# GpSimd issues x's stores and moves from the first convolution on, and seven smoothing pieces are split into high and low parts

### What does this kernel compute?

```python
# layer 0: smoothing, then 4 nearest neighbours, then a convolution with both
z = leaky_relu(lap_mul(A, x) @ W1 + b1, 0.1)      # lap_mul: d[:, None] * (A @ (d[:, None] * x)), d = 1/sqrt(row sums)
S = exp(-sqrt(max(d2(z), 0) + 1e-10) / 2); S = S where rank < 4 else 0
x = layernorm(x + lap_mul(S + A, x) @ W2 + b2)
# layer 1: two convolutions
x = layernorm(x + relu(A @ (relu(A @ (x @ W1) + b1) @ W2) + b2))
# layer 2: hyperbolic convolution: A @ (gamma * XW) over A @ (gamma - 1), tanh, artanh, row norms
x = layernorm(x + hyperbolic(x, A, W))
# layer 3: normalised adjacency
x = layernorm(x + (s[:, None] * (A + I) * s[None, :]) @ (x @ W3))
```

### What does the change do?

Two parts. Seven pieces of panel 3 in the first pass (quarters 2 and 3 without their first piece), which were multiplied whole, are split; ScalarE and VectorE get their `high` and `low` work, and the row sums of panel 3 are read one piece earlier. From GCN1 on, the moves and stores of x, which ScalarE issued among its finishing steps, are issued by GpSimd in a loop of its own; it waits for the DMAs of a panel and then raises the semaphores that ScalarE's DMAs raised.

```diff
-SPLIT = [m for m in range(len(SMOOTHED)) if m >= len(EARLY) and m - len(EARLY) not in WHOLE_LATE]
+SPLIT_EARLY = [STREAMED_AS[NTH_LOAD[at_piece]] for at_piece in pieces_of(3, 2, 3)][1:]
+SPLIT = SPLIT_EARLY + [m for m in range(len(SMOOTHED)) if m >= len(EARLY) and m - len(EARLY) not in WHOLE_LATE]
...
 # GpSimd, after its gathers
+            def store_x(s, p, dst):
+                pool.wait_ge(flag(f"y_up{s}"), KT * (p + 1))
+                pool.dma_start(dst[place(s, p)], t2[:, :]).then_inc(out_x, 16)
+            def move_x(s, block, src):
+                pool.dma_start(xf[BUF[s]][:, block * KT:(block + 1) * KT, :], rows(src[:, :])).then_inc(out_x, 16)
+            for p in range(PANELS):
+                pool.wait_ge(flag("gcn1_x"), p + 1)
+                move_x(GCN2, place(GCN1, p), t2)
+                pool.wait_ge(out_x, 16 * (p + 1))
+                pool.sem_inc(x_moved[GCN2], 16)
...
+            for p in range(PANELS):
+                store_x(HYPER, p, x_dram[NORMED])
+                pool.wait_ge(flag(f"new_x{HYPER}"), p + 1)
+                move_x(NORMED, place(HYPER, p), t0)
+                pool.wait_ge(out_x, 16 * (3 * PANELS + 2 * (p + 1)))
+                pool.sem_inc(x_moved[NORMED], 16)
+                pool.sem_inc(x_stored[HYPER], 16)
+            for p in range(PANELS):
+                store_x(NORMED, p, out)
+                pool.wait_ge(out_x, 16 * (5 * PANELS + p + 1))
+                pool.sem_inc(x_stored[NORMED], 16)
...
 # ScalarE, HYPER's finishing steps (those of GCN1, GCN2 and NORMED lose theirs likewise)
-                    if q == 11:
-                        store_x(s, p)
-                        act.wait_ge(flag(f"new_x{s}"), p + 1)
-                        move_x(NORMED, place(s, p), t0)
...
 # ScalarE, first pass
                 finish(SUMS, p, 0)
+                if p == PANELS - 1:
+                    for m in SPLIT_EARLY[:HI - 1]:
+                        high_early(m)
                 finish(SUMS, p, 1)
                 finish(SUMS, p, 3)
+            for m in SPLIT_EARLY[HI - 1:]:
+                high_early(m)
...
 # VectorE, first pass
-                        LAST_SUMMED[3]: ((3, 5), (3, 0), (3, 2), (3, 3))}
+                        LAST_SUMMED[3]: ((3, 5),)}
...
+            low_late(SPLIT_EARLY[0])
+            finish(SUMS, 3, 0)
+            finish(SUMS, 3, 2)
+            for m in SPLIT_EARLY[1:HI - 1]:
+                low_late(m)
+            finish(SUMS, 3, 3)
+            for m in SPLIT_EARLY[HI - 1:]:
+                low_late(m)
...
 # TensorE, first pass
-            multiply(3, 2, 0, 2)
+            multiply(3, 2, 0, 1)
             read_sums(3)
-            multiply(3, 2, 2)
+            multiply(3, 2, 1)
             multiply(3, 3)
```

More of the change, by code:

```diff
@@ L93 @@
     KNN: {"pe": {4: (4,), 5: (6,)}, "act": {0: (0,), 5: (5,), 7: (9, 10)}, "dve": {0: (0, 1, 2, 3), 6: (8,), 7: (9, 10)}},
-    GCN2: {"pe": {1: (2,), 5: (6,), 6: (8,)}, "act": {0: (0, 1, 5), 6: (6, 7, 8), 7: (9,), 8: (10, 11), 9: (12, 13)},
+    GCN2: {"pe": {1: (2,), 5: (6,), 6: (8,)}, "act": {0: (0, 1, 5), 6: (6, 7, 8), 7: (9,), 8: (10, 11), 9: (12,)},
            "dve": {0: (4, 5), 6: (6, 7), 7: (9, 10), 8: (11,), 9: (12, 13)}},
-    HYPER: {"pe": {1: (2,), 5: (6,)}, "act": {0: (0, 1, 4, 5, 6), 6: (7,), 7: (8,), 8: (9, 10, 11)},
+    HYPER: {"pe": {1: (2,), 5: (6,)}, "act": {0: (0, 1, 4, 5, 6), 6: (7,), 7: (8,), 8: (9, 10)},
             "dve": {0: (4, 5, 6), 6: (7,), 7: (8,), 8: (9, 10, 11)}},
@@ L488, in _ @@
                         ).then_inc(gathers[n], 16)
+            out_x = flag("out_x")
+            def store_x(s, p, dst):
[9 more added lines that the diff above has]
+            for p in range(PANELS):
+                store_x(GCN2, p, x_dram[HYPER])
+                pool.wait_ge(flag("gcn2_g"), p + 1)
+                pool.wait_ge(flag(f"new_x{GCN2}"), p + 1)
+                move_x(HYPER, place(GCN2, p), t1)
+                pool.wait_ge(out_x, 16 * (PANELS + 2 * (p + 1)))
+                pool.sem_inc(x_moved[HYPER], 16)
+                pool.sem_inc(x_stored[GCN2], 16)
+            for p in range(PANELS):
[5 more added lines that the diff above has]
+                pool.sem_inc(x_stored[HYPER], 16)
+            for p in range(PANELS):
+                store_x(NORMED, p, out)
+                pool.wait_ge(out_x, 16 * (5 * PANELS + p + 1))
+                pool.sem_inc(x_stored[NORMED], 16)
         @block.scalar
@@ L518, in high_early @@
                 act.wait_ge(held_free, len(HELD))
-                if m >= len(EARLY) + HI:
+                if m >= STREAMED_AS[HELD[-1]] + 1 + HI:
                     act.wait_ge(raw_free, released(SMOOTHED[m - HI][0]))
@@ L531, in store_x @@
                 act.wait_ge(flag(f"y_up{s}"), KT * (p + 1))
-                dst = out if s == NORMED else x_dram[{KNN: GCN2, GCN2: HYPER, HYPER: NORMED}[s]]
-                act.dma_start(dst[bass.ds(place(s, p), 1)].rearrange("o p n -> (o p) n"), t2[:, :]).then_inc(x_stored[s], 16)
+                act.dma_start(x_dram[GCN2][bass.ds(place(s, p), 1)].rearrange("o p n -> (o p) n"), t2[:, :])\
+                   .then_inc(x_stored[s], 16)
             def move_x(s, block, src):
@@ L608, in finish @@
                         act.activation(t2[:, :], e1, ACT.Copy).then_inc(flag("gcn1_x"), 1)
-                        act.wait_ge(flag("gcn1_x"), p + 1)
-                        move_x(GCN2, place(s, p), t2)
                 if s == GCN2:
@@ L639, in finish @@
                         act.activation(c[:, 5, :], c[:, 5, :], ACT.Tanh).then_inc(flag("gcn2_tanh"), 1)
-                    if q == 13:
-                        act.wait_ge(flag("gcn2_g"), p + 1)
-                        act.wait_ge(flag(f"new_x{s}"), p + 1)
-                        move_x(HYPER, place(s, p), t1)
                 if s == HYPER:
@@ L680, in finish @@
                         root(s, p)
-                    if q == 9:
-                        store_x(s, p)
             def root(s, p):
```

### Where does the old version spend its time?

One profiled execution on the slowest core, in us unless ns is written; L12 is line 12 of the kernel. 1 busy time (PEld: TensorE's weight loads), 2 busy tenths in 40 slices (PEclk: granted clock), 3 DMA queues, 4 the chain that ended last, 5 costly groups with the idle time before them and its releaser, 6 DMA issues.

```text
span 1604.2 us, 17649 instructions
## 1 busy us (share of the span) xinstructions
PE 1481.4 (92%) x5928; PEld 1028.8 (64%) x5928; DVE 1211.2 (76%) x1520; ACT 740.1 (46%) x564; POOL 293.3 (18%) x326
## 2 busy tenths in 40 slices
PE   0658999989999998999999999999999999999996
PEld 0324456756666655555768888877777677767775
DVE  6888747848999985554977786787867888787776
ACT  0000026636656652221447665666646657354443
POOL 0000000016656627777600000000000000000000
PEclk9979999999999999999999999999999999999999
DMA  9997787748898889899789996999979898699992
GB/s 381 421 414 284 282 281 274 290 195 325 335 357 332 360 325 368 326 376 381 264 333 366 373 369 260 391 356 353 373 278 366 333 347 352 255 365 356 347 370 89
DMA packets 84566, 529.60 MB, mean 330 GB/s; under 512 B 12513, under 2 KB 17633, under 8 KB 29857
## 3 DMA queue, kind: packets, MB, share of 16 engines
q1 hardware_dynamic: 61488, 480.28, 76.8%
q10 hardware_dynamic: 14960, 36.18, 6.0%
q0 software_dynamic: 8064, 12.47, 2.6%
HBM read 440.80 MB, written 75.50 MB: 322 GB/s over the span
## 4 chain that ended last, share of the span: by engine, by line
PE 47%; DVE 8%; issue 4%; ACT 2%; POOL 1%; DMA 1%; DVEq 0%; ACTq 0%
PE ps L1247 22%; PE ps L1253 11%; PE ps L1238 10%; DVE low L775 3%; PE ps L1200 2%; ACT high L512 2%; POOL gathered L485 1%; PE ps L1219 1%; DVE t L802 1%; DMA xh<-t 1%; DVE stats L788 1%; PE ps L1205 0%; DVE t L923 0%; PE ps L1194 0%; PE ps L1343 0%
## 5 line engine op out<-in xcount | busy, mean ns | idle before, releaser
L775 DVE TENSOR_TENSOR low<-raw,high 128x2048 fp32r<-128x2048 f32 x225 | 505.7, 2289 | 141.7 <-ACT high L512 139.1
L512 ACT ACTIVATE high<-raw 128x2048 fp32r<-128x2048 f32 x225 | 422.7, 1909 | 131.9 <-PE ps L1253 61.2
L1247 PE MATMUL ps<-high,xh 128*128 128x512 f32 x964 | 309.8, 403 | 4.6 <-ACT high L512 3.7
L1247 PE MATMUL ps<-high,xl 128*128 128x512 f32 x964 | 297.7, 390 | 0.0
L1238 PE MATMUL ps<-raw,xh 128*128 128x512 f32 x632 | 278.6, 595 | 1.1 <-ACT scores L717 1.1
L1253 PE MATMUL ps<-low,xh 128*128 128x512 f32 x964 | 260.4, 392 | 15.3 <-DVE low L775 15.3
L1253 PEld LDWEIGHTS ps<-low,xh 128*128 128x128 f32 x964 | 180.6, 188 | 57.5 <-DVE low L775 20.6
L1247 PEld LDWEIGHTS ps<-high,xh 128*128 128x128 f32 x964 | 179.1, 188 | 54.0 <-issue 13.2
L1238 PEld LDWEIGHTS ps<-raw,xh 128*128 128x128 f32 x632 | 120.1, 191 | 138.2 <-issue 134.6
L1247 PEld LDWEIGHTS ps<-high,xl 128*128 128x128 f32 x964 | 181.0, 188 | 38.2
L717 ACT ACTIVATE scores<-ps 128x1024 f32<-128x1024 f32 x128 | 128.8, 1025 | 84.1 <-PE ps L1424 68.4
(11 more groups left out here) (192 smaller groups left out, 1266.2 us busy)
## 6 DMA issues: line engine op xcount, KB each, us to landing
raw<-at SPq DMA_DIRECT2D x388, 1024.0 KB, 6.2
score_rows<-scores SPq DMA_DIRECT2D x31, 2048.0 KB, 6.6
xh<-t ACTq DMA_DIRECT2D x24, 512.0 KB, 8.2
raw_held<-at SPq DMA_DIRECT2D x8, 1024.0 KB, 13.1
xr<-x_in ACTq DMA_DIRECT2D x12, 512.0 KB, 8.5
x_after<-t ACTq DMA_DIRECT2D x12, 512.0 KB, 6.8
xr<-x_after ACTq DMA_DIRECT2D x12, 512.0 KB, 6.8
scaled_rows<-t ACTq DMA_DIRECT2D x4, 512.0 KB, 7.9
```

What stands on the lines that cost most here:

```text
L512: act.activation(high[:, q % HI], raw[:, slot_of(s, q)], ACT.Copy).then_inc(hi_ready, 1)
L775: TT(low[:, slot], raw[:, slot], high[:, q % HI].bitcast(F32), ALU.subtract).then_inc(lo_ready, 1)
L1247: mm(acc(p, i * BANK, BANK), x_part[:, at_tile + j, :], chunk(high[:, q % HI, j], i), start=(q, j) == (0, 0) and x_part is xh[b], stop=False)
```

### What were the times without the change?

| what | value |
|---|---|
| time, median of 3 runs | 1606.69 us (1606.58 to 1606.7) |
| the profiled execution: its own time | 1606.02 us |
| the profiled execution: span | 1604.2 us |
| PE busy | 1481.4 us (92%) |
| DVE busy | 1211.2 us (76%) |
| ACT busy | 740.1 us (46%) |
| POOL busy (its last instruction falls in the KNN stage) | 293.3 us (18%) |
| moves into xh issued by ACT, us from issue to landing | median 8.2 |
| the last store of `out` is issued at | 1601.18 us |

### Faster or slower?

The kernel needs nearly the same time, 0.32% more.

The change made the kernel slower: 1611.73 us (median of 10 runs, 1608.49 to 1613.84) against 1606.7 us (10 runs), ratio 1.0032, 95% interval 1.0021 to 1.0042. Timed once more beside the experiments it took 1609.23 us against 1607.45 us, ratio 1.0010 (0.9997 to 1.0024), an interval that just includes no change.

A forecast was written before the change was run, and what follows sets the result against it. TensorE, busy 92% of the span, was taken to bound the kernel. Split -2.5 us, GpSimd issuing -2 us, border and last store +1.5 us: -3 us, so 1603.6 us, range 1600 to 1608.

The forecast's parts named there:

- I add ... 0.5 us for the last store: End of the kernel: GpSimd reports a panel only when store and move have both landed, costing 0.5 us more.
- The strongest way to slower: Three borders and last store: GpSimd's DMAs some 3 us later each, about 1614 us; slower by over 0.2%: chance 0.15.
- The split, forecast 2.5 us off: Seven panel 3 pieces: 5.0 us saved on TensorE, 2 to 3 us lost waiting for VectorE; net about 2.5 us.
- What the lead met later: Late pieces: the split's net gain of about 2.5 us carries on, because TensorE sets the pace there too.
- GpSimd's waiting in ScalarE's place, forecast 2 us off: HYPER panels: high part comes early, TensorE then waits for VectorE's low part; about 0.6 us a panel, 2 us in all.
- the border 1 us more: Border to NORMED, where a move comes last: GpSimd reports only after store and move have landed, 1 us more.

The follow-up runs named there:

- moves alone: The kernel before with only GpSimd's 12 moves and 8 stores of the stages before NORMED, no split, output stores on ScalarE: 1606.21 us against 1607.45, ratio 0.9998.

### Why was the prediction wrong?

The forecast was 1603.6 us, 3 us less; the kernel took 1611.73 us, 5.0 us more than before, and 1.8 us more when it was timed again. The main cause is the end of the kernel: GpSimd, which now issues the last stores of the output, runs its closing DRAIN (the control instruction that each engine runs when its program is over), 4.65 us long, behind the last store, and the final barrier waits for it. Before, that DRAIN lay in the middle of the kernel and cost nothing.

- **The step that failed: "I add ... 0.5 us for the last store".** It measured 5.1 us: from the last read of the accumulator to the end 14.16 us before, 19.24 us after, the same in both traces of the change. Of this 0.26 us is the later issue, 0.31 us the longer way from issue to the end of the wait on it (2.96 against 2.65 us), and 4.5 us lies between that point and the end (4.9 against 0.4 us): the DRAIN. With only the four output stores given back to ScalarE the kernel took 1603.13 us (ratio to before 0.9990) and the tail was 14.16 us again; with only these stores moved to GpSimd in the old kernel it took 1609.89 us (ratio 1.0020); and with GpSimd only waiting for the last store in the old kernel, issuing nothing, it took 1609.22 us (ratio 1.0013). That is the cause shown by taking it away and by adding it alone. I had looked at the issue and the landing of the store, and not at what an engine does after its last instruction.
- **The strongest way to slower** was named as GpSimd's DMAs starting or landing some 3 us later at four places. The last place was right, its reason was not: neither the moves nor the last store land 3 us later. The 12 moves from the first convolution on take a median of 4.3 to 4.5 us from issue to landing in the four traces in which GpSimd issues them and 4.5 to 4.8 us in the four with ScalarE; the last store takes 2.96 us from issue to the end of the wait in three traces with GpSimd, 2.65 or 2.66 us in four of the five with ScalarE and 2.99 us in the fifth. The Trainium skill, "DMA: Bandwidth & Descriptors", Specifications, puts the first byte of a DMA issued by GpSimd at about 1 us and of one issued by ScalarE at about 0.6. The usual 0.3 us between the last stores lies near that difference; the moves do not show it.
- **The split, forecast 2.5 us off.** The mechanism was right: 2.15 us of TensorE's 5.0 us saved went to the wait for VectorE, which had panel 3's x to make. One trace of four with the split shows a net gain of 2.4 us; in the other three, which show 0.9 us, the granted clock went from 2.4 to 1.2 GHz for 3.4 us behind that wait, worth half of it, 1.7 us. The same wait stands in the trace where the clock did not fall, so the wait alone does not settle it. In none of the four traces without the split did the clock fall there.
- **What the lead met later.** Between the late pieces, the last of the smoothing pass, and the KNN stage the clock is halved for 3.4 us in some traces and for 13.7 us in others; the stretch from the product with W1 behind the last smoothing piece to the first piece of A in the KNN stage then takes 234.4 to 235.1 us or 236.9 to 237.1 us. The long form stands in three of four traces with the split and in one of four without. Whether the split brings it on is open; the time of the split alone (1605.85 us, ratio 0.9994, 0.9983 to 1.0006) leaves room for at most 2.7 us of gain.
- **GpSimd's waiting in ScalarE's place, forecast 2 us off, the border 1 us more.** Measured 1.0 to 1.5 us off over the three HYPER panels, 0.2 to 0.5 us each where VectorE's 0.6 us of idle time had been counted in full: TensorE's wait for ScalarE's high part (1.25 us) became a wait for VectorE's low part (1.27 us instead of 0.22). At the border to NORMED the first NORMED panel comes 0.5 to 0.8 us later in the four traces with GpSimd's moves, but also 0.6 us later with the split alone, where ScalarE moves: GpSimd issues the last move some 0.27 us later than ScalarE with or without the split. From its issue to TensorE's start it then takes 9.19 to 9.49 us with GpSimd and 8.98 to 9.57 with ScalarE, so that no later landing is shown. By the first trace these parts sum to 5.1 - 0.9 - 1.4 + 0.5 = 3.3 us, between the two timings of the change (5.0 and 1.8 us).
- **A part that nobody had counted** lies at the border from KNN to GCN1. The granted clock is halved there for 3.4 us, behind a wait of 2.09 us that all eight traces have; 32 matmuls then take 15.6 us instead of 13.9. It happens in the three traces in which GpSimd issues the output's stores (both of the change, and these stores alone) and in none of the other five. Those stores come 600 us later, and why they should go with it is open; three traces may agree by chance. The DRAIN is seen without it: the kernel in which GpSimd only waits for the last store lacks this part, and its tail is 2.7 us longer than before, its time 2.9 us. With runs that spread over 8 us, the timings can't tell 1 to 2 us more or less.

### What carries over to other kernels?

Look at which engine's program ends last, and at its DRAIN in the full list of the trace: a GpSimd that waits or issues to the very end put 2.7 to 4.6 us behind the last store in these kernels. Let GpSimd's program end early and give the last stores to ScalarE, whose closing DRAIN took 0.008 us here (SyncE's took 0.007, but no run gave it the last store); taking GpSimd off the last four stores gave back the loss without giving up its other moves. A wait taken off one engine is worth only what the next engine in line leaves: 6.5 us of ScalarE's idle time became at most 0.5 us a panel.

### What did the runs show of the hardware that was not expected?

GpSimd's closing DRAIN grows with the number of plain DMAs that its program had issued, in every kernel that had long ended its gathers when it drained:

```
GpSimd's plain DMAs   DRAIN us        kernel
 0                    2.678           before, GpSimd only waits for the end
 4                    3.013           before, output stores on GpSimd
20                    4.320, 4.320    change with output stores on ScalarE; moves alone
24                    4.647, 4.647    change, two traces
```

A line through the first and last entry, 2.68 us and 0.082 us for each DMA, gives 3.01 us for 4 and 4.32 us for 20. It does not go by how long ago the last DMA was: 3.0 us before the DRAIN with 4 and with 24 DMAs, 9.4 to 9.5 us with 20, 800 us with none. Each of these DMAs carries 512 KB, so that their number and their bytes are not told apart. All these programs also issue 252 indirect DMAs before; what share of the 2.68 us belongs to them was not tried. The Trainium skill, "VectorE: DVE Perf Modes", section "The DRAIN you can't avoid", states that the DRAINs of the sequences before and behind a kernel take about 12 ns on all five engines. Whether it means the closing DRAINs seen here, which the trace ties to a line of the kernel's program, is not certain. ScalarE's 8 ns and SyncE's 7 ns lie near its figure; GpSimd's 2.7 to 4.6 us do not, and for this kernel the measurement decides. TensorE's and VectorE's are listed with 2.0 and 2.1 us, but they begin while their engine's last instructions still run and end 0.24 and 0.05 us behind these.
